# Moving four context loads from SyncE's DMA queue to ScalarE's in a gated, quantised matmul with a feed-forward step

**Trace summary.** One profiled execution on the slowest core, in us unless ns is written; L12 is line 12 of the kernel. 1 busy time (PEld: TensorE's weight loads), 2 busy tenths in 40 slices (PEclk: granted clock), 3 DMA queues, 4 the chain that ended last, 5 costly groups with the idle time before them and its releaser, 6 DMA issues.

```text
span 113.0 us, 1710 instructions
## 1 busy us (share of the span) xinstructions
PE 103.0 (91%) x634; PEld 57.2 (51%) x638; DVE 81.1 (72%) x131; ACT 51.2 (45%) x48; POOL 59.6 (53%) x72
## 2 busy tenths in 40 slices
PE   2995587899899999999999999999999999999980
PEld 2994453334355546446446444454464554643660
DVE  0639778358988799794444309898989999999320
ACT  4005895897580753999998100037443030030000
POOL 3233767930884124988999990222059999200000
PEclk9999999999999999999999999999999999999999
DMA  3789999999999999300031342100000130040441
GB/s 92 224 326 423 417 407 410 407 413 404 412 412 404 413 410 400 155 7 3 35 151 64 128 186 115 71 0 0 0 3 0 72 119 0 0 186 0 186 145 49
DMA packets 6489, 21.62 MB, mean 191 GB/s; under 512 B 848, under 2 KB 1104, under 8 KB 6480
## 3 DMA queue, kind: packets, MB, share of 16 engines
q1 hardware_dynamic: 6336, 21.50, 48.4%
q10 hardware_dynamic: 144, 0.00, 0.1%
HBM read 17.31 MB, written 4.19 MB: 190 GB/s over the span
## 4 chain that ended last, share of the span: by engine, by line
PE 71%; DMA 8%; ACT 6%; DVE 5%; POOL 3%; issue 3%; SPq 2%; DVEq 0%
PE spare_bank L734 24%; PE ffn_bank L734 18%; DMA y<-x 8%; PE yT_bank L708 5%; PE att_bank L717 5%; PE ffn_bank L779 5%; PE spare_bank L717 3%; ACT ctx_u L386 3%; PE ffn_bank L717 3%; PE yT_bank L717 3%; ACT x_u L391 2%; PE yT_bank L779 2%; PE att_bank L708 2%; DVE x_stats L467 1%; DVE y L506 1%
## 5 line engine op out<-in xcount | busy, mean ns | idle before, releaser
L316 POOL TENSOR_TENSOR y<-y,bias_g 128x1024 f32<-128x1024 f32 x8 | 21.6, 2720 | 0.0
L386 ACT ACTIVATE ctx_u<-ctx_raw,par,inv 128x1024 uint8<-128x1024 f32 x15 | 18.1, 1229 | 5.6 <-DMA ctx_raw<-ctx_kv 5.6
L303 POOL TENSOR_SCALAR ctx_q<-ctx_u,nzero 128x1024 bf16<-128x1024 uint8 x15 | 16.7, 1121 | 5.4 <-ACT ctx_u L386 5.3
L407 ACT ACTIVATE norm<-y,y_beta,y_alpha 128x1024 f32<-128x1024 f32 (+1 forms) x9 | 10.2, 1145 | 17.4 <-POOL y_beta L295 17.3
L292 POOL TENSOR_TENSOR y_alpha<-y_var,neg_half 128x1 f32<-128x1 f32 x8 | 4.4, 549 | 21.9 <-DVE y_var L510 21.9
L563 DVE SCALAR_TENSOR_TENSOR w_differs<-w,w_raw 128x1024 uint8<-128x1024 f16 x8 | 14.7, 1854 | 0.0
L734 PE MATMUL spare_bank<-w,n_lo 128*128 128x512 f16 x64 | 14.6, 379 | 0.0
L734 PE MATMUL spare_bank<-w,n_hi 128*128 128x512 f16 x64 | 14.6, 379 | 0.0
L717 PE MATMUL att_bank<-ctx_q,aT 128*128 128x512 bf16 x46 | 11.6, 379 | 3.2 <-POOL ctx_q L303 3.0
L467 DVE BATCH_NORM_STATS2 x_stats<-y 128x6 f32<-128x512 f32 x16 | 10.3, 682 | 4.4 <-DMA y<-x 4.3
L516 DVE BATCH_NORM_STATS2 y_stats<-y 128x6 f32<-128x512 f32 x16 | 10.3, 685 | 1.6 <-DVE y L506 0.6
(11 more groups left out here) (78 smaller groups left out, 147.5 us busy)
## 6 DMA issues: line engine op xcount, KB each, us to landing
ctx_raw<-ctx_kv SPq DMA_DIRECT2D x16, 512.0 KB, 14.0
w_raw<-w_t SPq DMA_DIRECT2D x8, 512.0 KB, 15.4
y<-x SPq DMA_DIRECT2D x7, 512.0 KB, 15.6
out<-y SPq DMA_DIRECT2D x7, 512.0 KB, 2.6
y<-x SPq DMA_DIRECT2D x2, 256.0 KB, 3.0
bias_g<-bias SPq DMA_DIRECT2D x1, 512.0 KB, 16.3
out<-y SPq DMA_DIRECT2D x1, 256.0 KB, 2.0
out<-y SPq DMA_DIRECT2D x2, 128.0 KB, 2.0
```

What stands on the lines that cost most here:

```text
L303: nc.gpsimd.tensor_scalar(ctx_q[:, k, :], ctx_u8[:, k, :], nzero2[:, :], 1.0, ALU.add, ALU.mult).then_inc(ctx_q_pool, 1)
L316: nc.gpsimd.tensor_tensor(y[:, t, :], y[:, t, :], bias_g[:, :], ALU.add).then_inc(y_bias_ready, 1)
L386: nc.scalar.activation(ctx_u8[:, k, :], ctx_raw[:, k, :], ACT.Identity, bias=zero2, scale=inv2[:, :]).then_inc(ctx_u8_ready, 1)
L407: nc.scalar.activation(norm[:, t % 2, cols], y[:, t, cols], ACT.Identity, bias=y_beta[:, t:t + 1], scale=y_alpha[:, t:t + 1]).then_inc(nor ...
```

**Old kernel.**

| what | value |
|---|---|
| time, median of 3 runs | 114.93 us (114.77 to 114.95) |
| time of the profiled execution | 114.9 us |
| its span | 113.0 us |
| TensorE busy | 103.0 us, 91% of the span |
| VectorE busy | 81.1 us, 72% |
| GpSimd busy | 59.6 us, 53% |
| ScalarE busy | 51.2 us, 45% |
| chain that ended last | PE 71%, DMA 8%, ACT 6%, DVE 5%, POOL 3%, issue 3%, SPq 2% |
| granted TensorE clock | 9 tenths or more in all 40 slices |

**Task.**

```python
def fake_quant(x, s, z):
    return (clip(round(x / s + z), 0, 255) - z) * s

att = matmul(fake_quant(layernorm(x), s1, z1), fake_quant(ctx, s2, z2))
x = x + tanh(g_xattn) * att
ffn = einsum('bsi,oi->bso', layernorm(x), weight * weight_scale) + bias
x = x + tanh(g_ffn) * ffn
```

**Patch.** The loads of the first batch's context tiles 0 to 3 are issued by ScalarE, right behind that of the parameters and ahead of the wait for it. SyncE issues x0, x1, x2, x3 in a row and goes on with context tile 4. Destinations, sizes, semaphores and all waits stay.

```diff
             for h in range(NH):
                 sp.dma_start(y[:, 0, half(h)], x_rows[0][:, half(h)]).then_inc(first_half_in if h == 0 else x_in[0], 16)
-            load_ctx(0, 0)
-            load_x(1)
-            load_ctx(0, 1)
-            load_x(2)
-            load_ctx(0, 2)
-            load_ctx(0, 3)
-            load_x(3)
+            for t in range(1, TPB):
+                load_x(t)
             for k in range(KH, KT):
                 load_ctx(0, k)
             for k in range(KT):
@@ -373,6 +368,8 @@
         @block.scalar
         def _(act):
             act.dma_start(par[:, :], params).then_inc(params_in, 16)
+            for k in range(KH):
+                act.dma_start(ctx_raw[:, k, :], ctx_rows[0, k // PAIR, k % PAIR]).then_inc(ctx_in[k], 16)
             act.wait_ge(params_in, 16)
             nc.scalar.activation(tanh_g[:, :], par[:, 0:2], ACT.Tanh).then_inc(tanh_ready, 1)
```

**Effect.** New time over old: 1.018, so slower.

| what | before | after |
|---|---|---|
| time, median | 114.77 us (114.02 to 114.95) | 116.61 us (116.23 to 118.00) |
| ratio after to before | | 1.018 (95% interval 1.0123 to 1.0237) |
| profiled execution | 114.9 us, span 113.0 | 117.45 us, span 115.7 |
| x0's second half landed | 4.27 us | 6.57 us |
| x1, x2 landed | 9.6, 12.2 us | 9.2, 11.8 us |

The kernel became 1.8% slower. A second comparison of the same two kernels gave 116.71 against 114.86 us, ratio 1.0196 (1.0133 to 1.0259). Ratios leave out executions that fell in a slower state, so one can differ from the quotient of two medians. The profiled execution of the kernel after took 0.84 us more than its median.

What follows compares the result with a forecast made beforehand. The head was taken as bound by x2's load through statistics and ScalarE to ctx3's quantisation, then TensorE. Delay of 0.6 us less 0.1 slack gave +0.5, cut to +0.3 for the dip: 115.2 us, 8 in 10 between 114.3 and 116.2.

Steps and rivals of the forecast that it cites:

- which load the second queue would delay: Head loads: x1 and x2 each wait for half a context load more, 0.6 us later; less 0.1 slack, +0.5 us.
- a shift of the head reaches the end almost in full: From head to end: TensorE carries nearly all that follows, so a head shift passes on almost in full.
- earlier context buys little: ScalarE at the head: x1's quantisation waits for its root until 12.69 us, whenever ctx0 and ctx1 land.
- the four issues on ScalarE are free: Start of ScalarE: the four context load issues go to it while it is idle; no work is removed.
- the dip in the DMA rate: Loads at 3.5 to 6.5 us, 139 to 229 GB/s: a second queue may fill part, cutting +0.5 to +0.3 us.
- the prediction's best case: Head: dip filled (some 0.6 MB, 1.5 us), everything lands early, shifted GpSimd and VectorE order frees 0.4 us: 114.4 us.

**Why the prediction was wrong.**

The direction was right, by luck in so far as the two loads that were charged for it came earlier and not later, and the size was not: 115.2 us with a range of 114.3 to 116.2 and a loss of about 0.3 us was forecast, and 116.61 us was measured, a loss of 1.84 us between medians.

**The step that failed: which load the second queue would delay.** The prediction charged x1 and x2, at 0.6 us each. They landed earlier than before: x1 at 9.2 us for 9.6, x2 at 11.8 for 12.2. SyncE issues them earlier now (1.65 for 2.12 us in x1's case), and up to 9.2 us the loads ran at 251 GB/s for 230; how much each of these did was not tested. The prediction had no term for the load already under way when ScalarE's queue starts. x0's second half is issued at 1.17 us by SyncE, and ctx0 now goes out at 1.16 us from ScalarE; before, ctx0 was issued at 1.65 us behind it in the same queue. The half landed at 6.57 us instead of 4.27.

**The main cause, shown.** The late second half of x0 makes the loss. With all queues as changed, and only x0's early work rebuilt so that it does not wait for that half (the first half used twice), the kernel took 114.65 us beside 114.86 for the kernel before, ratio 0.9984 (0.9951 to 1.0017), where the change alone gave 1.0196. Why the half is late is shown by two further runs. With ctx0 alone moved to ScalarE's queue it landed after 5.2 us again, x1's statistics began at 11.95 us instead of 9.80, and the kernel took 116.20 us, ratio 1.0084 (1.0038 to 1.0131). With the four context loads issued only behind ScalarE's tanh, at 3.83 us, it landed after 3.3 us.

**How 2.3 us of lateness passes on.** VectorE works in a fixed order, so x1's statistics stand behind x0's. They began 2.48 us late. Half a microsecond of the lateness was slack: before, x0's quantisation ended at 7.64 us and TensorE's warming transposes released it only at 8.17. Two further losses hang on the late half:

- x0's quantisation on VectorE now falls together with GpSimd's centring of ctx0, which came early, and took 1.69 us instead of 0.81. With GpSimd made to wait until x0 was quantised, it took 0.81 again and the kernel 115.84 us, ratio 1.0109 (1.0035 to 1.0183), for 1.018 (1.0123 to 1.0237).
- TensorE sat idle for 2.14 us waiting for the second context tile, and its granted clock then was 0.50 at 18 to 20 us in the profiled execution. With more filling matmuls in that gap the clock was 1.00 and the kernel took 116.27 us, ratio 1.0114 (1.0038 to 1.019). So a loss stays with the clock whole. That the low clock adds to it is likely and not shown: of nine executions of the changed kernel, the four with a mean granted clock of 0.996 or more took 115.42 to 116.61 us and the five with 0.985 or less 116.37 to 118.00, while three executions of the kernel before with 0.985 took 114.73 to 115.19.

Four profiles put sizes on the parts, as estimates from single executions. The span was 113.0 us before. With the changed kernel it was 113.7 in an execution where x0's quantisation kept its 0.81 us and the clock was whole, and 115.7 where the quantisation took 1.69 us and the clock was low. The kernel with more filling matmuls had a slow quantisation (1.60 us) at a whole clock, and its span was 114.5. The three steps are 0.7, 0.8 and 1.2 us.

The prediction's premise that a shift of the head reaches the end almost in full held only in part. In the execution with the span of 113.7 us x1's statistics start 1.4 us late (11.18 for 9.80) and the end comes 0.7 us late; in the run without the wait on x0's half they start 0.64 us late and the time is that of before. Something comes back: before, a small GpSimd step ahead of x3's quantisation took 0.90 us, beside VectorE's quantisation of ctx5 from 19.37 us; in the changed kernel, and in the run without the wait, it took 0.34 us.

```profile
19.33 0.90 POOL L287 TENSOR_SCALAR x_delta<-x_nmean,x_alpha,par 128x1 f32<-128x1 f32 x1
19.37 0.81 DVE L495 TENSOR_SCALAR ctx_u<-ctx_raw,inv,par 128x1024 uint8<-128x1024 f32 x1
...
21.65 0.34 POOL L282 TENSOR_SCALAR x_delta<-x_nmean,x_alpha,par 128x1 f32<-128x1 f32 x1
```

The first two lines are of the kernel before, the third of the kernel after. That this step makes up the whole difference is not shown.

**The step that held: earlier context buys little.** ctx0 landed 0.9 us earlier, at 7.5 us, and no step of the chain gained by it; ScalarE's work on x1 waited for its root, now until 15.17 us. That the four issues on ScalarE are free also held: its tanh ended 0.7 us later (4.74 for 4.06), and the GpSimd step behind it still ended at 5.47, ahead of the root at 7.86.

**The step left half right: the dip in the DMA rate.** From 4.5 to 6.5 us the rate rose from 182 to 244 GB/s, and the share of the DMA engines in use from 0.70 to 1.00. From 3.5 to 6.5 us it rose from 190 to 252 GB/s, which is about 0.19 MB more (62 GB/s over 3 us), where the prediction's best case had 0.6. So a second queue did fill part of the dip, but the gain went to ctx0 and not to x0's half, which was wanted first.

The Trainium skill (DMA: Bandwidth & Descriptors, "Issuing engines are not separate DMA queues") says that DMAs started from different engines run on the same 16 DMA engines and interleave, and that spreading them saves only issue time. On the interleaving the traces agree: with only the first half ahead of it and ctx0 behind it in one queue the second half landed after 3.1 us, and after 5.4 us with ctx0 beside it in another. That only issue time is saved they do not bear out here: the rate rose as said from 182 to 244 GB/s at 4.5 to 6.5 us, a time for which SyncE had seven loads issued in the kernel before too.

What stays open: what lets the granted clock fall in some executions and not in others after the same wait is not known, nor why the rate is low in the first microseconds. Why ctx0 alone on ScalarE's queue brought only about half of the loss (ratio 1.0084 for 1.018) is not explained either. And no run here gave x0 the DMA engines alone with ctx0 still early. Putting the four issues behind ScalarE's tanh cured x0 (x1's statistics at 9.80 us), but ctx0 then landed at about 11.95 us and the kernel took 117.84 us.

**What to carry to other kernels.**

A queue gives an order, and moving a load to another queue takes that order away from whatever stood ahead of it. Before such a move, look for the transfer that is in flight when the second queue starts and ask what waits for it: here a quarter-megabyte half tile, first in the chain of a fixed-order engine, was worth more than four context loads of which none stood on the chain before. Then see which instructions of VectorE and GpSimd the new times bring together.

**What the runs showed of the hardware that was not expected.**

- A 512 KB load issued at nearly the same moment from a second queue delayed a 256 KB load by 2.1 us (landing after 5.2 us for 3.1), and with three more such loads behind it by 2.3. The reverse is seen too: ctx0, 512 KB, issued at 3.83 us on an otherwise empty second queue beside a filled first one, landed 8.1 us later, where issued at 1.16 us it took 6.3 us.
- VectorE's quantisation (fp32 in, bytes out) and GpSimd's centring (bytes in, bf16 out) slow each other. With GpSimd 0.46 us behind VectorE, GpSimd took 1.34 us for 1.12. With GpSimd 0.06 to 0.07 us ahead (with ctx0 alone moved, and with more filling matmuls), VectorE took 1.60 us for 0.81. The Trainium skill (SBUF — State Buffer, "Who interferes with whom") says that the two share a port pair, which whoever issues first holds for its whole instruction while the other is blocked, where VectorE runs in a mode that uses both pairs. These traces agree on the order: the first to start kept its time. They show less than a full block: waiting for the other's end and then running alone would have made 1.47 and 1.86 us, an estimate from the same rows. In the changed kernel's first profile VectorE's record starts 0.03 us ahead of GpSimd's, and yet VectorE was the slow one, with 1.69 us.
- TensorE's clock was granted at 0.50 (1.2 GHz) at 18 to 20 us after 2.14 us of idle time and a few short products, and at 1.00 (2.4 GHz) when 24 more matmuls had filled most of that gap. It was also at 1.00 there in three other profiles with such a wait unfilled: another execution of the changed kernel (2.36 us), that with GpSimd made to wait for x0's quantisation (2.13 us), and that without the wait on x0's half (2.36 us).
